# A backtracked path table whose low 16 bits hold steps of the address, with the looked-up column copied at each step

### What does this kernel compute?

```python
def _align_one(small, large):          # small: 12,544 context rows, large: 128 rows
    D = _pairwise_euclidean(small, large)
    R = _dtw_cost(D)                   # r = d + min(up, left, diag)
    i_idx, j_idx, valid = _backtrack(R, T_small, T_large)
    contrib = small[i_idx] * valid[:, None]
    return jnp.zeros((T_large, d)).at[j_idx].add(contrib)
x = x + L1_xattn(ctx_1024, layernorm(x))
```

### What was edited?

The table becomes `moves`, 32 bits an entry, in the place of the cost rings and of `picks_of`. The low half of an entry is the distance from this entry's address to the next one to be looked at (in 16-bit units, two for a context row); the high half is 1 where the stay in the column ends in a diagonal step. The scan's constants (`RESET`, the scale of the flags) are set so that one scan makes both halves. A step of the walk loads the low half into a register, copies both halves of the looked-up position from all 128 partitions into `found`, and subtracts the register from the address. After the walk DVE keeps of `found` the diagonal (each column's own entry), in two pieces of 112 and 16 columns, and makes weights of a triangular matrix; a PE product with a column of ones gives the columns' row numbers, and a second product gives the marks to all partitions for the masks. The 128x25088 iota of POOL and the two memsets of `marks` are gone; a few small constants are made earlier.

```diff
 BIG = 1e30
-RESET = 32768.0
+RESET = 131072.0
+MOVE_DIAG = 65538.0
+SPLIT = 16
 RG = 2
...
         index_add = sb("index_add", [P, 2])
-        picks_of = arena[0:P, 0:NCTX].bitcast(I16)
         own = [region(ch + EW * n, EW) for n in range(3)]
...
         at_e = ch + 6 * EW
-        dist_c = arena[0:P, at_e:at_e + NCTX // 2].bitcast(I16)
+        moves = arena[0:P, 0:NCTX].bitcast(I32)
+        move_halves = arena[0:P, 0:NCTX].bitcast(I16)
+        found = region(23200, P, 2)
+        own_found = region(23456, 2, P)
+        row_moves = [region(23712 + 2 * n, 2) for n in range(2)]
+        not_below = region(23720, P + 1)
+        weights = [region(23852 + 130 * n, P + 1) for n in range(2)]
+        ones = region(24112, P)
         going_up, diag = [[region(at_e + NCTX // 2 + BCH * (2 * m + n), BCH) for n in range(2)] for m in range(2)]
...
         picks = 42100
-        marks = region(picks, P + 1)
         mask = [region(picks + 136 + P * n, P) for n in range(2)]
...
                "rings_set", "edge_stored", "edge_clear", "scan_done", "row_inputs", *[f"own_in{n}" for n in range(3)], *[f"left_in{n}" for n in range(3)],
-               "picks_ready", "marks_ready", "mask_ready", "columns_ready", "index_ready", "zero_stored",
+               "found_ready", "marks_ready", "path_ready", "columns_ready", "index_ready", "zero_stored",
                *[f"rows_in{n}" for n in range(RB)], *[f"prefix_stored{n}" for n in range(RB)], "prefix_ready", "sums_in", "hi_in", "lo_in", "expanded")
...
             nc.gpsimd.memset(zero_row[0:1, :], 0.0).then_inc(S["rings_set"], 1)
-            nc.gpsimd.iota(block_ends[:, :], pattern=[[-1, 2]], base=2 * FR, channel_multiplier=2 * FR, allow_small_or_imprecise_dtypes=True).then_inc(S["rings_set"], 1)
-            nc.gpsimd.iota(index_add[:, :], pattern=[[1, 2]], base=1, channel_multiplier=0, allow_small_or_imprecise_dtypes=True).then_inc(S["rings_set"], 1)
-
-            pool.wait_ge(S["scan_done"], TS)
-            pool.wait_ge(S["edge_stored"], 16)
-            for z in range(TR):
-                pool.wait_ge(S[f"cost_stored{z}"], 16 * ((TNB - 1 - z) // TR + 1))
-            nc.gpsimd.iota(picks_of, pattern=[[1, 2 * NCTX]], base=0, channel_multiplier=0, allow_small_or_imprecise_dtypes=True).then_inc(S["picks_ready"], 1)
-            pool.wait_ge(S["picks_ready"], 1)
+            nc.gpsimd.iota(block_ends[:, :], pattern=[[1, 2]], base=2 * (NCTX - 1) - 2 * FR, channel_multiplier=-2 * FR, allow_small_or_imprecise_dtypes=True).then_inc(S["rings_set"], 1)
+            nc.gpsimd.iota(index_add[:, :], pattern=[[1, 2]], base=2 * (NCTX - 1) + 1, channel_multiplier=0, allow_small_or_imprecise_dtypes=True).then_inc(S["rings_set"], 1)
+            nc.gpsimd.memset(ones, 1.0).then_inc(S["rings_set"], 1)
+            nc.gpsimd.memset(found[:, 0, 0:1], 2.0 * (NCTX - 1)).then_inc(S["rings_set"], 1)
+            nc.gpsimd.memset(found[:, 0, 1:2], 0.0).then_inc(S["rings_set"], 1)
+
             pool.wait_ge(S["dist_c_ready"], P // BP)
-            hi = NCTX - 1
+            end = 2 * (NCTX - 1)
             for j in range(P - 1, 0, -1):
-                away = pool.value_load(dist_c[j:j + 1, bass.ds(hi, 1)])
-                mark = nc.s_assert_within(2 * hi - away, 0, 2 * (NCTX - 1), skip_runtime_bounds_check_because="a stay ends at or after its first row")
-                nc.gpsimd.tensor_copy(marks[:, j:j + 1], picks_of[:, bass.ds(mark, 1)]).then_inc(S["marks_ready"], 1)
-                hi = mark >> 1
+                back = pool.value_load(move_halves[j:j + 1, bass.ds(end, 1)])
+                nc.gpsimd.tensor_copy(found[:, j, :], move_halves[:, bass.ds(end, 2)]).then_inc(S["found_ready"], 1)
+                end = nc.s_assert_within(end - back, 0, 2 * (NCTX - 1), skip_runtime_bounds_check_because="a stay ends at or after its first row")
...
                 act.wait_ge(S["gain_sign_ready"], 2 * n + 2)
-                nc.scalar.activation(diag[n % 2], diag[n % 2], ACT.Relu).then_inc(S["diag_ready"], 1)
+                nc.scalar.activation(diag[n % 2], diag[n % 2], ACT.Relu, scale=MOVE_DIAG).then_inc(S["diag_ready"], 1)
...
                 act.wait_ge(S["dist_c_ready"], n + 1)
-                nc.scalar.activation(carry[:, n % 2:n % 2 + 1], dist_c[:, (n + 1) * BCH - 1:(n + 1) * BCH], ACT.Identity).then_inc(S["carry_ready"], 1)
+                nc.scalar.activation(carry[:, n % 2:n % 2 + 1], moves[:, (n + 1) * BCH - 1:(n + 1) * BCH], ACT.Identity).then_inc(S["carry_ready"], 1)
...
             link(nc.vector.memset(pair[0:1, 1:2], 0.0))
+            nc.vector.tensor_scalar(not_below[:, 1:P], causal[:, 1:P], 0.0, None, ALU.is_ge)
+            nc.vector.memset(not_below[:, P:P + 1], 0.0)
+            link(nc.vector.memset(not_below[:, 0:1], 0.0))
+            link(nc.vector.memset(not_below[0:1, 0:1], 1.0))
...
                     dve.wait_ge(S["carry_ready"], n)
-                nc.vector.tensor_tensor_scan(dist_c[:, n * BCH:(n + 1) * BCH], step_up[s], diag[s], carry[:, (n + 1) % 2:(n + 1) % 2 + 1],
+                if n == 0:
+                    for z in range(TR):
+                        dve.wait_ge(S[f"cost_stored{z}"], 16 * ((TNB - 1 - z) // TR + 1))
+                    dve.wait_ge(S["edge_stored"], 16)
+                nc.vector.tensor_tensor_scan(moves[:, n * BCH:(n + 1) * BCH], step_up[s], diag[s], carry[:, (n + 1) % 2:(n + 1) % 2 + 1],
                                              ALU.add, ALU.max).then_inc(S["dist_c_ready"], 1)
...
-            nc.vector.memset(marks[:, P:P + 1], 2.0 * (NCTX - 1)).then_inc(S["marks_ready"], 1)
-            nc.vector.memset(marks[:, 0:1], 0.0).then_inc(S["marks_ready"], 1)
-            dve.wait_ge(S["rings_set"], 10)
-            dve.wait_ge(S["marks_ready"], P + 1)
-            nc.vector.tensor_scalar(mask[0], marks[:, 0:P], block_ends[:, 0:1], None, ALU.is_le).then_inc(S["mask_ready"], 1)
+            def own_moves(lo, hi, n):
+
+                link(nc.vector.tensor_tensor(own_found[:, :, lo:hi], found[:, lo:hi, :].rearrange("p j k -> p k j"),
+                                             ident[:, lo:hi].rearrange("p (o j) -> p o j", o=1).broadcast_to((P, 2, hi - lo)), ALU.mult))
+                link(nc.vector.tensor_reduce(row_moves[n], own_found[:, :, lo:hi], AX.X, ALU.add))
+
+            dve.wait_ge(S["found_ready"], P - SPLIT)
+            own_moves(SPLIT, P, 0)
+            link(nc.vector.tensor_scalar(weights[0], not_below, row_moves[0][:, 0:1], None, ALU.mult))
+            link(nc.vector.scalar_tensor_tensor(out=weights[0][:, 0:P], in0=minus[:, :], scalar=row_moves[0][:, 1:2], in1=weights[0][:, 0:P], op0=ALU.mult, op1=ALU.add))
+            dve.wait_ge(S["rings_set"], 13)
+            dve.wait_ge(S["found_ready"], P - 1)
+            own_moves(0, SPLIT, 1)
+            link(nc.vector.scalar_tensor_tensor(out=weights[1], in0=not_below, scalar=row_moves[1][:, 0:1], in1=weights[0], op0=ALU.mult, op1=ALU.add))
+            nc.vector.scalar_tensor_tensor(out=weights[1][:, 0:P], in0=minus[:, :], scalar=row_moves[1][:, 1:2], in1=weights[1][:, 0:P],
+                                           op0=ALU.mult, op1=ALU.add).then_inc(S["path_ready"], 1)
             dve.wait_ge(S["columns_ready"], 1)
-            nc.vector.tensor_tensor(row_of, bank[:, 5, 0:2], index_add[:, :], ALU.add).then_inc(S["mask_ready"], 1)
-            dve.wait_ge(S["mask_ready"], 2)
+            nc.vector.tensor_tensor(row_of, index_add[:, :], bank[:, 5, 0:2], ALU.subtract).then_inc(S["path_ready"], 1)
+            dve.wait_ge(S["path_ready"], 2)
             nc.vector.tensor_scalar(row_of, row_of, 1, None, ALU.arith_shift_right).then_inc(S["index_ready"], 1)
-            nc.vector.scalar_tensor_tensor(out=mask[1], in0=marks[:, 1:P + 1], scalar=block_ends[:, 1:2], in1=mask[0],
-                                           op0=ALU.is_le, op1=ALU.subtract).then_inc(S["mask_ready"], 1)
+            dve.wait_ge(S["marks_ready"], 1)
+            nc.vector.tensor_scalar(mask[0], bank[:, 6, 0:P], block_ends[:, 0:1], None, ALU.is_ge).then_inc(S["path_ready"], 1)
+            dve.wait_ge(S["path_ready"], 3)
+            nc.vector.scalar_tensor_tensor(out=mask[1], in0=bank[:, 6, 1:P + 1], scalar=block_ends[:, 1:2], in1=mask[0],
+                                           op0=ALU.is_ge, op1=ALU.subtract).then_inc(S["path_ready"], 1)
...
                 last.then_inc(S["diff_ready"], 1)
-            pe.wait_ge(S["marks_ready"], P + 1)
+            pe.wait_ge(S["path_ready"], 1)
             for n in range(2):
-                last = nc.tensor.matmul(bank[:, 5, n:n + 1], marks[:, n:n + P], ident[:, 0:1], start=True, stop=True)
+                last = nc.tensor.matmul(bank[:, 5, n:n + 1], weights[1][:, n:n + P], ones[:, 0:1], start=True, stop=True)
             last.then_inc(S["columns_ready"], 1)
-            pe.wait_ge(S["mask_ready"], 3)
+            nc.tensor.matmul(bank[:, 6, 0:P + 1], ones, weights[1], start=True, stop=True).then_inc(S["marks_ready"], 1)
```

(2 more changed lines are left out.)

### What does the profiler show before the change?

The page is one execution under the profiler, slowest core; times in us unless marked ns, Lnnn a source line. Parts: engine busy times, 40 slices in busy tenths (PEclk is TensorE's granted clock), DMA queues, the critical chain, the costliest instruction groups (busy, mean ns, idle before and its releaser), DMA issues.

```text
span 913.5 us, 13302 instructions
## 1 busy us (share of the span) xinstructions
PE 623.0 (68%) x5097; PEld 381.6 (42%) x5097; DVE 459.8 (50%) x742; ACT 322.7 (35%) x626; POOL 152.0 (17%) x276
## 2 busy tenths in 40 slices
PE   6999999879989788795978983333335970000785
PEld 3444444357767557463335552222223530000473
DVE  4777777550000161624015778999998893000325
ACT  3555666458878623211541110000000871000242
POOL 3455554420000000004000000000002601223000
PEclk9999999979999975998995555555555995555758
DMA  7656676410070080900997427333681740000200
GB/s 255 213 200 229 219 240 211 138 57 4 4 268 4 10 328 0 343 6 0 263 321 214 133 83 177 93 94 93 162 225 36 213 142 6 0 0 0 60 1 6
DMA packets 71832, 115.30 MB, mean 126 GB/s; under 512 B 7676, under 2 KB 45022, under 8 KB 71705
## 3 DMA queue, kind: packets, MB, share of 16 engines
q1 hardware_dynamic: 49050, 88.66, 31.6%
q10 hardware_dynamic: 22624, 25.54, 8.8%
q0 software_dynamic: 96, 0.26, 0.1%
HBM read 85.30 MB, written 29.14 MB: 125 GB/s over the span
## 4 chain that ended last, share of the span: by engine, by line
PE 48%; DVE 26%; ACT 8%; POOLq 6%; issue 5%; DMA 4%; POOL 2%; SPq 0%; ACTq 0%; DVEq 0%
DVE arena L983 9%; PE bank L1306 7%; PE bank L1292 7%; DVE maxes L809 7%; PE bank L1144 6%; PE bank L1106 6%; ACT arena L643 5%; PE bank L1095 5%; POOLq L573 4%; DVE arena L1014 3%; PE bank L1256 3%; DMA query_blocks<-norms_d 2%; POOL arena L575 2%; PE bank L1272 2%; POOLq L575 2%
## 5 line engine op out<-in xcount | busy, mean ns | idle before, releaser
L983 DVE TENSOR_TENSOR_SCAN arena<-arena,bank 64x197 f32<-64x197 f32 x191 | 119.3, 624 | 74.5 <-PE bank L1306 44.3
L1306 PE MATMUL bank<-arena,shift 64*64 64x1 f32 x380 | 69.8, 251 | 103.8 <-DVE arena L983 103.6
L809 DVE TENSOR_REDUCE maxes<-bank 128x4 f32<-128x1792 f32 (+3 forms) x53 | 106.5, 2009 | 53.8 <-PE bank L1106 53.8
L1306 PEld LDWEIGHTS bank<-arena,shift 64*64 64x64 f32 x380 | 53.6, 199 | 130.7 <-DVE arena L983 126.2
L643 ACT ACTIVATE arena<-bank 128x1024 f32<-128x1024 f32 (+1 forms) x94 | 89.7, 1008 | 29.3 <-PE bank L1144 29.3
L1095 PE MATMUL bank<-arena,w_kv 128*128 128x448 f32 (+3 forms) x212 | 89.8, 547 | 2.4 <-POOL arena L547 2.4
L1292 PE MATMUL bank<-arena,w_kv 128*128 128x196 f32 (+1 forms) x176 | 80.6, 570 | 13.1 <-DMA query_blocks<-norms_d 8.9
L537 POOL TENSOR_TENSOR norm_rows<-norm_rows 128x256 f32<-128x256 f32 x97 | 70.5, 727 | 92.5 <-ACT query_blocks L618 86.5
L722 ACT ACTIVATE arena<-bank,choice_consts 128x784 f32<-128x784 f32 x16 | 14.0, 908 | 166.0 <-PE bank L1329 164.0
L987 DVE TENSOR_TENSOR arena<-arena 64x196 f32<-64x196 f32 x190 | 67.6, 356 | 6.5
L604 ACT ACTIVATE arena<-bank,b_keys,keep 128x448 f32<-128x448 f32 (+3 forms) x53 | 38.2, 721 | 81.4 <-PE bank L1095 81.4
(11 more groups left out here) (200 smaller groups left out, 889.7 us busy)
## 6 DMA issues: line engine op xcount, KB each, us to landing
norm_rows<-in_ctx SPq DMA_DIRECT2D x49, 256.0 KB, 3.0
prefix_d<-norm_rows SPq DMA_DIRECT2D x49, 256.0 KB, 2.1
arena<-in_ctxT SPq DMA_DIRECT2D x32, 392.0 KB
arena<-in_ctxT ACTq DMA_DIRECT2D x12, 896.0 KB, 6.0
cost_d<-arena SPq DMA_DIRECT2D x27, 344.8 KB, 3.5
arena<-cost_d ACTq DMA_DIRECT2D x10, 788.0 KB, 5.8
dist_d<-arena ACTq DMA_DIRECT2D x32, 197.0 KB, 4.8
arena<-dist_d SPq DMA_DIRECT2D x18, 344.8 KB
```

The costliest lines, as they stand in the source:

```text
L809: nc.vector.tensor_reduce(maxes[:, :, SLOT[n]:SLOT[n] + 1], bank[:, 4:8, 0:num], AX.X, ALU.max).then_inc(S["tops_taken"], 1)
L983: nc.vector.tensor_tensor_scan(cost_ring[0:TL, at:at + TW], pair[0:TL, :], dist_ring[n][0:TL, s % TU * TW:(s % TU + 1) * TW], bank[0:TL, 4 ...
L1306: nc.tensor.matmul(bank[0:TL, 4 + s % 2, 0:1], shift[0:TL, 0:TL], cost_ring[0:TL, at:at + 1], start=True, stop=True).then_inc(S["row_input ...
```

### How long did it take before?

| | before |
|---|---|
| median of 3 runs | 915.81 us (911.39 to 927.1) |
| profiled execution, time | 915.23 us |
| profiled execution, span | 913.5 us |
| PE busy | 623.0 us (68%) |
| DVE busy | 459.8 us (50%) |
| ACT busy | 322.7 us (35%) |
| POOL busy | 152.0 us (17%) |
| granted TensorE clock, mean | 0.772 |
| chain that ended last, lines of the walk | POOLq L573 4%; POOL L575 2%; POOLq L575 2% |

### What happened to the run time?

Change in run time: -1.1%.

The changed kernel takes 905.83 us (median of 20 runs, 901.13 to 913.96) against 918.29 us (20 runs, 910.7 to 929.99): a ratio of 0.9887, 95% interval 0.9861 to 0.9913. By the ratio, which is taken over the runs in the fast state alone, it is 1.1% faster, about 10.4 us; the two medians over all runs differ by 12.5 us.

The account below looks back on a forecast made before the run. The prediction took POOL's serial walk as the bound, 0.62 us a step; 915.8 - 14.5 (walk) + 1.2 (work behind it) = 902.5 us, pulled up to 904 us, between 893 and 914.

Parts of the forecast that it names:

- Where the bound lies: In the path walk: POOL's queue binds, 79.2 us for 127 steps, 0.62 us each; the iota's removal frees nothing.
- The load stays: In each walk step: the register load, 280 ns, remains in the changed kernel.
- What leaves the step: In each walk step: arithmetic ahead of the copy goes, 0.62 to 0.51 us a step, 14.5 us saved over 127.
- 114 ns group: In each walk step: register arithmetic for the mark, 114 ns, taken as gone.
- 81 ns group: In each walk step: register arithmetic for the next address, 81 ns, taken as kept.
- The weaker case: In each walk step: copy still needs its own address group of about 81 ns; only 33 ns go, 4 us saved.
- The copy of a pair costs no more: In each walk step: the main estimate adds no time for copying two numbers; the copy, 185 ns, is largely covered.
- The feared end: In walk and tail: pair copy and separate address groups add 0.08 us to queue, 2 us to tail; about 928 us.
- The path behind the walk: Between last copy and first indirect read, 2.4 us before: pick, reduction and two weighted sums add an estimated 1.2 us.
- The sum: Whole kernel: 915.8 - 14.5 + 1.2 = 902.5 us, pulled up slightly to 904 us.

### Why the prediction held, and which step of it didn't

**The main cause.** The kernel is 1.1% faster because the path walk on POOL went from 79.2 to 67.1 us, and it did since the register arithmetic of a step fell from 195 to 103 ns. POOL's queue runs load, arithmetic and dispatch one after the other, so a step (0.528 us) is their sum: a 0.27 us load, 0.10 us of arithmetic and, as what is left, some 0.15 us of dispatch. Five kernels with this load and one copy a step show it: whatever their table and their order, a step is 0.424 to 0.429 us plus its arithmetic, which was 103 to 195 ns. Storing distances in units of the address leaves one subtraction where there were a doubling, a subtraction and a shift. With a shift and a doubling put back into the changed kernel the arithmetic rose by 47 ns and a step by 46 ns. That is half of the 92 ns; which operations the other 45 ns were isn't shown. In the kernel before, taking the copy from an address known ahead of the load took 46 ns of arithmetic off a step, so they may lie in the copy's address.

**Where the bound lies: right.** The walk was taken as bound by POOL's queue, 0.62 us for each of 127 columns, with the other engines idle, and the removed iota as worth nothing. The other engines were busy for 0.07 us in the 79.2 us of the walk before, and for 1.4 us in the walk after. The iota went, its 21 us of POOL's busy time with it, and the walk still starts right behind the last scan.

**The load stays: right.** Its median is 277 to 280 ns in every kernel that was run, even with the walk's copies left out (277 ns). The Trainium skill ("DMA: Bandwidth & Descriptors", section "Latency and other measured facts") gives a floor of about 600 ns for a `tensor_load`, without saying from which memory. Here the trace disagrees, with those 277 to 280 ns for a load of one 16-bit value from on-chip memory; the measurement decides.

**What leaves the step: right in kind, wrong in reason and size.** The prediction said that the copy would no longer wait for arithmetic on the loaded value, that the 114 ns group would go and the 81 ns group be kept: 14.5 us. In fact both groups stayed, at 37 and 66 ns, 92 ns less together: 127 x 0.092 = 11.7 us, against 12.1 us measured. And the copy's independence of the load earned nothing by itself: with the copy put behind the subtraction, hanging on the load again, the arithmetic stayed at 103 ns, the walk took 66.9 us and the kernel 0.9889 of the time before, the same as without that edit. Nor does the remaining subtraction run beside the copy at no cost, which the prediction expected: 47 ns more arithmetic behind an independent copy made a step 46 ns longer. The weaker case, a copy with an address group of its own at about 81 ns beside a kept group of 81 ns, named what happened but had both too dear: they are 37 and 66 ns.

**The copy of a pair costs no more: right.** The feared end was a copy of two numbers that lengthens the queue. It took 184 ns and that of one number 185 ns, and it runs beside the next load. What a copy puts on the path is its dispatch and address arithmetic, 0.12 us together, as the kernel with the walk's copies left out shows (0.40 us a step). The Trainium skill ("GPSIMD Engine Reference", section 3.1) puts a simple loop body at about one cycle per element; by that a second element would cost about 1 ns, an estimate. The two durations don't contradict it, but so small a cost can't be told from the trace, where the copies of one number alone lie between 184 and 190 ns.

**The path behind the walk: right.** 1.2 us were estimated for the work that has to follow the last column; four DVE operations now take 1.36 us ahead of the product, which began 0.06 us after the last copy before, and the first indirect read starts 3.7 us after the last copy instead of 2.4. The work on the first 112 columns did run during the last 16 steps, and the scans kept 3.48 us with 32-bit results.

**The sum, and some luck.** The sum was 915.8 - 14.5 + 1.2 = 902.5 us, pulled up to 904 us for the weaker case, and 905.83 us came. With the 12.1 and 1.3 us of the traces it would have been 905.0 us. But 915.8 us is the median of 3 runs; from the 918.29 us of 20 runs it would have been 907.5 us. That 904 us lies within 2 us of the result is thus in part luck: the walk was overrated by 2.4 us, the start was 2.5 us low, and the pull made up for a part.

### What carries over to other kernels?

In a serial walk through addresses on one engine, add up everything that its queue runs: the load, each group of register arithmetic, each dispatch. In these runs order and dependence inside the step counted only by the arithmetic that they bring: moving the copy changed nothing where the arithmetic stayed at 103 ns, and took 50 ns off a step where it fell from 195 to 149 ns. So read the groups in the trace and don't count on a group to vanish because nothing waits for it. Each arithmetic operation that the table's units make needless is paid back on every step; store in the table what the address needs, in the address's own units. Work on the looked-up values can move behind the walk onto wide engines, if most of it is done before the last steps arrive.

### What did the runs show of the hardware?

Every walk has a few steps that are longer by 0.2 to 0.3 us, between the arithmetic and the copy: in the changed kernel at 768.43, 785.28, 793.68, 802.28 and 819.09 us, in the kernel before at 772.65, 792.47, 802.37, 812.44 and 832.22 us. They are 16 or 32 steps apart in both, so they don't go by time. In the chain of waits of the changed kernel the gap ahead of a copy is 0.36 us at such a step, where it is 0.07 us at the one before:

```profile
767.54 0.07 issue
...
768.06 0.36 issue
```

All together this is some 1.4 us of a walk. The trace points to the fetching of instructions. During the walk the only transfers are packets of the instruction queue, four of about 8 KB each in the changed kernel from 760 to 826 us:

```profile
q14 instruction: 4, 0.03, 0.2%
```

One of them falls 0.6 to 0.7 us behind the start of the copy of each long step (at about 769.1, 785.9, 803.0 and 819.7 us), except the third, which is the shortest of the five (0.2 us longer than the others around it) and has none. With the walk's copies left out a step has half the queue instructions, and there are two such gaps of 0.32 us, at 771.22 and 797.31 us, 64 steps apart, each with a packet 1 us later. So the long steps go by the count of instructions. That the fetch itself holds the queue is not shown; no run altered it.

The granted TensorE clock behind the walk is not the same in every execution, and that moves about half as much time as this change. The 16 products of the last loop, in the profile of the kernel before and in that of the same kernel with only the copies of its walk altered (ns minimum/median/maximum):

```profile
L1366 PE MATMUL bank<-arena x16: 379/379/509, 902.8 to 910.1; 65*128 65x256 f32 x16
L1366 PE MATMUL bank<-arena x16: 631/634/796, 893.5 to 906.8; 65*128 65x256 f32 x16
```

The mean granted clock was 0.96 from 902 to 913 us in the first, nearly all at the 2.4 GHz level, and 0.50 from 892 to 910 us in the second, the 1.2 GHz level. The part behind the walk was 72.6 us in the first and 77.7 us in the second. A walk that is some microseconds shorter is therefore judged by its own stretch of the trace, and by many runs for the time.
